# Residual LayerNorm after a dense product: block turns on VectorE and a Pool epilogue in place of TensorE transposes

**Trace summary.** One profiled execution on the slowest core, in us unless ns is written; L12 is line 12 of the kernel. 1 busy time (PEld: TensorE's weight loads), 2 busy tenths in 40 slices (PEclk: granted clock), 3 DMA queues, 4 the chain that ended last, 5 costly groups with the idle time before them and its releaser, 6 DMA issues.

```text
span 722.3 us, 8146 instructions
## 1 busy us (share of the span) xinstructions
PE 711.9 (99%) x3142; PEld 586.4 (81%) x3142; DVE 648.4 (90%) x597; ACT 516.5 (72%) x327; POOL 43.7 (6%) x20
## 2 busy tenths in 40 slices
PE   8999999999999999999999999999999999999995
PEld 5888888888888888888888888888888888888884
DVE  5879888888888889999999999999999999999995
ACT  6877777777777776767767777767776767776762
POOL 0112211111112200000000000000000000000000
PEclk9999999999999999999999999999999999999999
DMA  9999999999999999999999999999999999999980
GB/s 331 420 425 424 426 426 426 424 419 401 398 400 415 395 385 386 372 382 400 368 408 387 372 406 387 372 404 395 363 399 407 361 402 397 375 406 380 405 300 15
DMA packets 44966, 277.42 MB, mean 384 GB/s; under 512 B 5120, under 2 KB 5760, under 8 KB 13696
## 3 DMA queue, kind: packets, MB, share of 16 engines
q1 hardware_dynamic: 44784, 276.65, 96.3%
q10 hardware_dynamic: 144, 0.26, 0.1%
HBM read 272.70 MB, written 4.19 MB: 383 GB/s over the span
## 4 chain that ended last, share of the span: by engine, by line
PE 98%; DMA 1%; DVE 1%; ACT 0%; SPq 0%; issue 0%; DVEq 0%
PE sums L357 32%; PE sums L344 32%; PE sums L349 32%; PE turned L389 1%; DMA raw<-head_l 1%; DVE o_sb L314 0%; DVE z L271 0%; ACT yT L222 0%; ACT a_hi L212 0%; DVE stats L275 0%; SPq L174 0%; SPq L164 0%; DVE stats L280 0%; SPq L180 0%; DVEq L93 0%
## 5 line engine op out<-in xcount | busy, mean ns | idle before, releaser
L265 DVE TENSOR_TENSOR a_lo<-raw,a_hi 128x2048 fp32r<-128x2048 f32 (+2 forms) x276 | 590.6, 2160 | 61.4 <-ACT a_hi L212 59.7
L212 ACT ACTIVATE a_hi<-raw 128x2048 fp32r<-128x2048 f32 (+2 forms) x276 | 495.4, 1796 | 172.4 <-PE sums L349 158.3
L344 PE MATMUL sums<-a_hi,x_hi 128*128 128x512 f32 x1024 | 278.9, 392 | 1.3 <-ACT a_hi L212 1.3
L349 PE MATMUL sums<-a_lo,x_hi 128*128 128x512 f32 x1024 | 277.5, 391 | 0.0
L357 PE MATMUL sums<-a_hi,x_lo 128*128 128x512 f32 x1024 | 274.7, 390 | 0.0
L349 PEld LDWEIGHTS sums<-a_lo,x_hi 128*128 128x128 f32 x1024 | 192.7, 188 | 41.5 <-DVE a_lo L265 1.5
L344 PEld LDWEIGHTS sums<-a_hi,x_hi 128*128 128x128 f32 x1024 | 191.8, 189 | 41.9 <-ACT x_hi L233 1.1
L357 PEld LDWEIGHTS sums<-a_hi,x_lo 128*128 128x128 f32 x1024 | 192.8, 188 | 40.4
L254 POOL TENSOR_TENSOR x_lo<-x_sb,x_hi 128x512 fp32r<-128x512 f32 x16 | 43.5, 2719 | 208.7 <-ACT x_hi L203 208.7
L314 DVE TENSOR_SCALAR o_sb<-z,mean,rstd 128x128 f32<-128x128 f32 x64 | 17.8, 342 | 0.0
L227 ACT ACTIVATE root<-var 128x4 f32<-128x4 f32 x16 | 3.3, 206 | 20.0 <-DVE var L292 20.0
(11 more groups left out here) (17 smaller groups left out, 26.0 us busy)
## 6 DMA issues: line engine op xcount, KB each, us to landing
raw<-adj_l SPq DMA_DIRECT2D x244, 1024.0 KB, 7.7
raw<-adj_l SPq DMA_DIRECT2D x16, 512.0 KB, 12.2
raw<-head_l SPq DMA_DIRECT2D x15, 256.0 KB, 6.4
x_sb<-x_l SPq DMA_DIRECT2D x15, 256.0 KB, 8.8
out_l<-o_sb SPq DMA_DIRECT2D x15, 256.0 KB, 8.0
raw<-head_l ACTq DMA_DIRECT2D x1, 256.0 KB, 3.3
out_l<-o_sb SPq DMA_DIRECT2D x2, 128.0 KB, 1.7
x_sb<-x_l SPq DMA_DIRECT2D x1, 192.0 KB, 3.3
```

The lines of the kernel that those rows point to most:

```text
L212: act.activation(a_hi[:, t % HI, cs], raw[:, t % RAW, cs], ACT.Copy).then_inc(hi_made, 1)
L265: vec.tensor_tensor(a_lo[:, t % LO, cs], raw[:, t % RAW, cs], a_hi[:, t % HI, cs].bitcast(F32), ALU.subtract).then_inc(lo_made, 1)
L344: pe.matmul(sums[:, bank], x_hi[:, k * CHUNKS + c], a_hi[:, t % HI, c], start=(k == 0 and c == 0), stop=False)
L349: mm = pe.matmul(sums[:, bank], x_hi[:, k * CHUNKS + c], a_lo[:, t % LO, c], start=False, stop=(k == TPG - 1 and c == CHUNKS - 1))
```

**Timings so far.**

| what | us |
|---|---|
| median of 3 runs (lowest to highest) | 723.97 (723.86 to 724.6) |
| the profiled execution, its own time | 724.1 |
| its span, first to last instruction | 722.3 |
| TensorE busy in the span | 711.9 (99%) |
| VectorE busy | 648.4 (90%) |
| ScalarE busy | 516.5 (72%) |
| Pool busy | 43.7 (6%) |
| mean granted TensorE clock | 0.998 of full |

**Reference program.**

```python
def _layernorm(x, axis=-1, eps=1e-05):
    m = jnp.mean(x, axis=axis, keepdims=True)
    v = jnp.var(x, axis=axis, keepdims=True)
    return (x - m) / jnp.sqrt(v + eps)

hidden = x * W
out = _layernorm(x + adj @ hidden, axis=-1)
```

**Modification.** Groups 0 to 14 get another epilogue; group 15 keeps the old one.

- x is loaded a second time, in the transposed layout, 256 KB a group (`xT`, L234), and added on VectorE in one instruction that also applies W and reads the sums from PSUM (L397).
- VectorE transposes the 128 x 512 result in 32 x 32 blocks (L404). A partition then holds, for 16 rows ("strips"), a quarter of the row's features: 32 elements each.
- The sum over 32 elements is made by VectorE (L408), split in high and low part (ScalarE, VectorE) and joined over the four quarters by one matmul with 32 moving columns and the matrix `quarter` (L566); VectorE adds the two parts (L417): the mean.
- Pool subtracts the mean in place (L360), ScalarE squares (L300), VectorE sums (L421), and a second small matmul (L574) gives the variance; root and reciprocal follow as before, but on 128 x 16; Pool scales into `rows` (L368), which SyncE stores.
- x in row layout goes through a ring of four buffers instead of staying whole, and its reload waits for `x_lo` instead of `x_hi`.
- The steps lie at +3 to +17 after the group's start, the store at +24.

```diff
-COPY_AFTER = 2
-TURN_AFTER = 2
-STATS_AFTER = 4
-ROOT_AFTER = 6
-NORM_AFTER = 7
-STORE_AFTER = 16
+TURN_AFTER = 3
+SUM_AFTER = 4
+SPLIT_SUM_AFTER = 5
+MEAN_AFTER = 8
+SQUARE_AFTER = 10
+SQUARES_SUM_AFTER = 11
+SPLIT_SQUARES_AFTER = 12
+VAR_AFTER = 15
+ROOT_AFTER = 16
+FACTOR_AFTER = 17
+STORE_AFTER = 24
...
+            def load_residual(g):
+                if g >= RESID:
+                    sp.wait_ge(zT_made, g - RESID + 1)
+                sp.dma_start(x_res[:, g % RESID], xT[g]).then_inc(res_loaded[g % RESID], 16)
...
-            def copy_sums(g):
-                act.wait_ge(tile_used, last_tile(g) + 1)
...
+            def high_of_sums(g):
+                act.wait_ge(sum_made, g + 1)
...
+                act.activation(sum_parts[:, 0], sum_z[:, :], ACT.Copy).then_inc(sum_hi_made, 1)
+            def square(g):
+                act.wait_ge(z_centred, g + 1)
...
+                act.activation(squares[:, :, :], zs[:, g % ZRING], ACT.Square).then_inc(squared, 1)
...
+            def centre(g):
+                pool.wait_ge(mean_made, g + 1)
+                pool.tensor_tensor(zs[:, g % ZRING], zs[:, g % ZRING],
+                                   mean_z[:, :].unsqueeze(2).to_broadcast([P, STRIPS, SQUARE]),
+                                   ALU.subtract).then_inc(z_centred, 1)
+            def scale(g):
+                pool.wait_ge(rstd_step, 4 * (g + 1))
+                if g:
+                    pool.wait_ge(rows_stored, 16 * g)
+                pool.tensor_tensor(rows[:, :, :], zs[:, g % ZRING],
+                                   rstd_z[:, :].unsqueeze(2).to_broadcast([P, STRIPS, SQUARE]),
+                                   ALU.mult).then_inc(strips_made, 1)
...
+            def turn(g):
+                vec.wait_ge(tile_used, last_tile(g) + 1)
+                vec.wait_ge(res_loaded[g % RESID], 16 * (g // RESID + 1))
...
+                vec.scalar_tensor_tensor(out=zT[:, :], in0=sums[:, g % BANKS], scalar=w_sb[:, 0:1],
+                                         in1=x_res[:, g % RESID], op0=ALU.mult, op1=ALU.add)\
+                   .then_inc(zT_made, 1)
...
+                vec.transpose(zs[:, g % ZRING].rearrange("p a b -> p (a b)"), zT[:, :]).then_inc(z_turned, 1)
+            def sum_up(g):
+                vec.wait_ge(z_turned, g + 1)
+                vec.reduce_sum(sum_z[:, :], zs[:, g % ZRING], axis=mybir.AxisListType.X).then_inc(sum_made, 1)
...
+            def spread_sums(g):
...
+                pe.matmul(turned[:, 0, 0:2 * STRIPS], quarter_r[:, :], sum_parts[:, :, :], start=True, stop=True)\
+                  .then_inc(sums_spread, 1)
```

More of the change, by code:

```diff
@@ L22 @@
 LO = 3
-XSEMS = 4
+XRING = 4
+RESID = 2
+ZRING = 2
+SQUARE = 32
 BANKS = 7
@@ L124, in resnorm_program @@
         consts_loaded = sem("consts_loaded")
-        x_loaded = [sem(f"x_loaded{i}") for i in range(XSEMS)]
+        quarter_made = sem("quarter_made")
+        x_loaded = [sem(f"x_loaded{i}") for i in range(XRING)]
+        res_loaded = [sem(f"res_loaded{i}") for i in range(RESID)]
         first_loaded = [[sem(f"first_loaded{t}_{c}") for c in range(CHUNKS)] for t in range(FINE)]
@@ L238, in _, with low_of_x @@
                 split_tile(t)
-                for done in epilogue_of(t, COPY_AFTER):
-                    copy_sums(done)
+                if t == 4 * FIRST:
+                    make_quarter()
+                for done in epilogue_of(t, SPLIT_SUM_AFTER):
+                    high_of_sums(done)
+                for done in epilogue_of(t, SQUARE_AFTER):
+                    square(done)
+                for done in epilogue_of(t, SPLIT_SQUARES_AFTER):
+                    high_of_squares(done)
                 for done in epilogue_of(t, ROOT_AFTER):
                     take_root(done)
-            copy_sums(GROUPS - 1)
-            take_root(GROUPS - 1)
+            copy_last_sums()
+            take_last_root()
         @block.gpsimd
         def _(pool):
-            for k in range(TPG):
+            def low_of_x(k):
                 cs = slice(k * CHUNKS, (k + 1) * CHUNKS)
@@ new lines, in factor @@
+            def factor(g):
+                vec.wait_ge(root_z_made, g + 1)
+                vec.reciprocal(rstd0_z[:, :], root_z[:, :]).then_inc(rstd_step, 1)
+                vec.wait_ge(rstd_step, 4 * g + 1)
+                vec.scalar_tensor_tensor(out=newton_z[:, :], in0=rstd0_z[:, :], scalar=-0.5, in1=rstd0_z[:, :],
+                                         op0=ALU.mult, op1=ALU.mult).then_inc(rstd_step, 1)
+                vec.wait_ge(rstd_step, 4 * g + 2)
+                vec.tensor_tensor(newton_z[:, :], newton_z[:, :], var_z[:, :], ALU.mult).then_inc(rstd_step, 1)
+                vec.wait_ge(rstd_step, 4 * g + 3)
+                if g:
+                    vec.wait_ge(strips_made, g)
+                vec.scalar_tensor_tensor(out=rstd_z[:, :], in0=newton_z[:, :], scalar=1.5, in1=rstd0_z[:, :],
+                                         op0=ALU.add, op1=ALU.mult).then_inc(rstd_step, 1)
@@ L272, in residual, with last_rows @@
+            def last_rows():
+                vec.wait_ge(sums_turned, 1)
+                vec.tensor_tensor(z[:, :, :], turned[:, :, :], x_sb[:, (TPG - 1) % XRING],
                                   ALU.add).then_inc(vec_step, 1)
-                vec.wait_ge(vec_step, done + 1)
-                for b in range(BLOCKS // 2):
+                vec.wait_ge(vec_step, 1)
+                for b in range(BLOCKS):
                     vec.bn_stats(stats[:, b], z[:, b]).then_inc(vec_step, 1)
[L277 to L281, removed]
+                vec.wait_ge(vec_step, 1 + BLOCKS)
@@ L317, in _ @@
             vec.memset(x_lo[:, NC - CHUNKS:].bitcast(F32), 0.0).then_inc(zeros_made, 1)
[L318 to L322, removed]
+            for t in range(TILES + FACTOR_AFTER):
+                if t < TILES:
+                    split_tile(t)
+                for done in epilogue_of(t, TURN_AFTER):
+                    turn(done)
+                for done in epilogue_of(t, SUM_AFTER):
+                    sum_up(done)
+                for done in epilogue_of(t, SPLIT_SUM_AFTER):
+                    low_of_sums(done)
+                for done in epilogue_of(t, MEAN_AFTER):
+                    mean_of(done)
+                for done in epilogue_of(t, SQUARES_SUM_AFTER):
+                    sum_squares(done)
+                for done in epilogue_of(t, SPLIT_SQUARES_AFTER):
+                    low_of_squares(done)
+                for done in epilogue_of(t, VAR_AFTER):
                     variance(done)
-                for done in epilogue_of(t, NORM_AFTER):
+                for done in epilogue_of(t, FACTOR_AFTER):
                     factor(done)
[L326 to L331, removed]
+            last_rows()
         @block.tensor
@@ L397, in _ @@
                 products(t)
-                for done in epilogue_of(t, TURN_AFTER):
-                    turn(done)
-            turn(GROUPS - 1)
+                for done in epilogue_of(t, SPLIT_SUM_AFTER):
+                    spread_sums(done)
+                for done in epilogue_of(t, SPLIT_SQUARES_AFTER):
+                    spread_squares(done)
+            turn_last()
 def kernel(x, adj, L0_gnn_W):
@@ L416 @@
         "x_l": np.ascontiguousarray(np.asarray(x).reshape(chunks, P, f).transpose(1, 0, 2)),
+        "xT_l": np.ascontiguousarray(np.asarray(x).reshape(groups, ROWS, f)[:-1].transpose(0, 2, 1)),
         "head_l": np.stack([adj_t[g, k].transpose(1, 0, 2) for g, k in order[:FINE]]),
@@ L423 @@
     aps = [nc.dram_tensor(name, a.shape, F32, kind="ExternalInput").ap() for name, a in arrays.items()]
-    out = nc.dram_tensor("out_l", [groups, P, ROWS // P, f], F32, kind="ExternalOutput").ap()
+    out = nc.dram_tensor("out_l", [groups, P, ROWS], F32, kind="ExternalOutput").ap()
     resnorm_program(nc, *aps, out)
     r = run_bass_kernel_spmd(nc, [arrays], core_ids=[0])
-    return r.results[0]["out_l"].transpose(0, 2, 1, 3).reshape(n, f)
+    out_l = r.results[0]["out_l"]
+    strips = out_l[:-1].reshape(groups - 1, f // SQUARE, SQUARE, ROWS // SQUARE, SQUARE)
+    last = out_l[-1].reshape(P, ROWS // P, f).transpose(1, 0, 2).reshape(ROWS, f)
+    return np.concatenate([strips.transpose(0, 3, 2, 1, 4).reshape(n - ROWS, f), last])
```

187 lines of the change are left out of this document (141 added, 46 removed).

**Effect.** Change in run time: +0.51%.

| kernel | median us (lowest to highest, runs) | ratio to before, 95% interval |
|---|---|---|
| before | 723.92 (723.51 to 724.6, 6) | |
| changed | 727.5 (727.23 to 728.3, 6) | 1.0051 (1.004 to 1.0061) |

The account below looks back on a forecast made before the run. TensorE was taken as the bound, 720.5 us after its savings; VectorE, asking 28.3 us per ten tiles against 27.4, adds 9.1 us of waiting: 729.6, or 729.5 us as median, range 720 to 738.

Parts of the forecast that it names:

- TensorE's own time: Turns removed save 6.9 us and small matmuls add 3.3, so 724.1 becomes 720.5 us if TensorE stays the bound.
- nearest is a transpose: 0.11 us: Each of 30 small matmuls on TensorE priced like a transpose, 0.11 us: +3.3 us in all, ends 0 and 6.8.
- VectorE's own work: New epilogue on VectorE costs 3.8 us a group against 4.1 for the old, beside 22.1 us of splits.
- rival 3: Block transpose on VectorE takes two cycles an element, +0.6 us a group: 737.9 us; chance 0.10.
- Pool's hold: Each of two Pool instructions a group takes 1.0 us from VectorE, read from one `x_lo`; 2.0 us per ten tiles.
- the 3.3 given as a sign: Sign that the forecast is right: splits on VectorE stretched to about 3.3 us, one behind each Pool instruction.
- the extra of 0.58: Lower reading of Pool's cost: only the 0.58 us by which the split after `x_lo` lengthened; would give 720.4 us.
- ScalarE's wait: ScalarE's square waits for Pool's centring with the next split queued behind, leaving VectorE idle 0.4 us a group.
- the forecast's lead: VectorE's splits run ahead of TensorE's need by 2.5 us, subtracted from the total lost before TensorE waits.
- the missing first scaling: No scaling precedes the first centring, so 1.0 us is subtracted from the 12.6 us lost over 14 groups.
- What was taken as nothing: No cost counted for the transposed x loads (otherwise up to 15 x 0.6 us), SyncE's store wait or the x ring's wait.
- Rival 4: Pool never gets in between two VectorE splits, so centring waits until VectorE starves: about 763 us; chance 0.04.

Follow-up runs that it names:

- experiment 1: Changed kernel with both Pool operations, centring and scaling, moved to VectorE: 721.66 us, ratio 0.9966 to the kernel before.
- experiment 2: Changed kernel with Pool's two operations shrunk to 128 x 1 fills, centring and scaling left out, signals kept: 721.51 us, ratio 0.9965 to the kernel before.
- experiment 3: Changed kernel with Pool's two operations replaced by longer fills that read nothing, centring and scaling left out: 721.72 us, ratio 0.9968 to the kernel before.
- experiment 4: Changed kernel with the square and all steps after it one tile later: 723.86 us, ratio 0.9996 to the kernel before.
- experiment 5: Changed kernel with only the centring moved from Pool to VectorE, scaling still on Pool: 721.92 us, ratio 0.997 to the kernel before.
- experiment 9: Kernel before, plus two Pool subtractions of 128 x 512 a group that feed nothing, with two full streams: 730.33 us, ratio 1.0086.
- experiment 11: Kernel before, plus two Pool subtractions a group that feed nothing, second operand 16 elements spread over 32 columns each: 724.0 us, ratio 1.0.
- experiment 8: Experiment 1's kernel with transposed x loaded for the first two groups only, right residual of 13 groups left out: 721.61 us, ratio 0.9964 to the kernel before.
- experiment 10: Kernel before, plus four Pool subtractions a group that feed nothing, with two full streams: 738.98 us, ratio 1.0204.

**Why the prediction came near, and where it was off.**

**What bounds the kernel.** Right: TensorE's own time fell, if by 2.3 us and not 3.6, and it lost more by waiting for `a_lo`, and only behind the first four groups. The mechanism was the one forecast, in both its parts (experiments 1 to 5), and no rival's.

**TensorE's own time: two prices, one of them off.** The step "nearest is a transpose: 0.11 us" was too low: a small matmul costs 0.16 us, 4.8 us for 30 instead of 3.3. So the time with TensorE as the bound is 721.5 to 721.7 us (experiments 1 to 3), not 720.4; 721.9 would be the sum by 0.16.

**VectorE's own work.** Forecast 3.8 us a group, found 4.0. The add and the block transpose take 1.41 us (276.52 to 277.93) instead of 1.32, the reciprocal step 0.79 (483.93 to 484.72) instead of 0.68. By form:

```profile
L397 DVE SCALAR_TENSOR_TENSOR zT<-sums,w_sb,x_res 128x512 f32<-128x512 f32 x15 | 11.2, 746 | 0.0
L404 DVE STREAM_TRANSPOSE zs<-zT 128x512 f32<-128x512 f32 x15 | 10.7, 712 | 0.5
L421 DVE TENSOR_REDUCE sum_sq<-squares 128x16 f32<-128x512 f32 x15 | 10.2, 679 | 0.0
```

The transpose takes 712 ns where a 512-column form of L265 takes 690, not the 1.2 us of rival 3, which is excluded. The Trainium skill (Vector Engine (DVE) Microarchitecture Reference, The reshape front-end and per-opcode configuration) states one element per cycle per lane for it; the trace agrees as far as the transpose costs no more than another pass over as many columns.

**Pool's hold.** Forecast 1.0 us each from `x_lo`, found 0.75 and 0.85: the kind of term was right, the row was of another form. `x_lo` reads two full streams and held 1.0; centring and scaling read one and a spread operand, and experiments 9 and 11 show a difference of this size, 0.25 us. The splits behind Pool took 3.04 and 3.13 us, not the 3.3 given as a sign. The weighing was right in kind: by the extra of 0.58 alone the answer was 720.4, by the whole hold slower.

**ScalarE's wait.** Forecast 0.4 us a group, found 0.43, and moved away by one tile it is gone.

**The sum.** TensorE alone takes 27.5 us for ten tiles, VectorE's own work 22.1 + 4.0; that leaves 1.4, and Pool and ScalarE take 0.75 + 0.85 + 0.43 = 2.0. Measured are 28.14: 0.64 us lost a group, not 0.9. With the forecast's lead and the missing first scaling, 14 x 0.64 less 0.75 less 2.5 is 5.7 us; measured 727.5 less 721.7 is 5.8. The forecast had 9.1. So it was 1.3 us too low on TensorE's own time and 3.3 too high on the waiting. That the total is only 2 us off is in part luck, since the two cancel. The mis-sized terms are the small matmul and Pool's hold.

**What was taken as nothing.** The second load of x: nothing (experiment 8). The store and the x ring show in no wait of TensorE.

**Rival 4**, that Pool never gets in between two splits, didn't occur here: centring and scaling ran at the first boundary in every group. But experiments 9 and 10 show that it isn't an empty worry: with two full streams Pool was passed over, in 9 by one split.

**What to carry to other kernels.**

Before moving elementwise work from a full engine to Pool, look at what one Pool instruction does to the other engine's instruction beside it: here it took 0.75 to 0.85 us of VectorE for work that VectorE does itself in 0.6 to 0.7, so the move was worth nothing, and the hand-over put a wait in front of a third engine on top. And count a wait by what is queued behind it: the square's wait cost 0.43 us a group only because the next split stood behind it, and one tile of distance removed it. When an engine is within a few per cent of the bound, price every new piece against the idle time of one period, not against its busy share in the page.

**What the runs showed of the hardware that wasn't expected.**

- The hold of a Pool instruction on VectorE changes with the form of its operands: 0.90 us with two full streams of 128 x 512, 0.65 with one operand spread from 16 elements, at the same place (the Newton step, 1.06 and 0.81 us). Pool's own time differs by as much, 1.29 and 1.05 us.
- Pool isn't always served in order of issue. With two full streams an instruction issued 0.17 us after a split had begun was passed by the next split and took 5.47 us, in twelve groups running of experiment 9, and in experiment 10 one took 9.87:

```profile
554.90 9.87 POOL L264 TENSOR_TENSOR spare<-x_sb 128x512 f32<-128x512 f32 x1 [5.94 <-DVE a_lo L277]
```

  The Trainium skill (SBUF — State Buffer, Who interferes with whom) says "Issue order, not op shape, decides who blocks." Taken by the times at which the profile has the instructions start, these rows differ, and the measurement decides. All Pool instructions with a spread operand took at most 3.10 us, so they were served at the first boundary; but so were those with two full streams at the other place (3.31 us). What decides stays open.
- A small matmul between large ones costs 0.16 us, a second one right behind it 0.087, so two in one place are cheaper than two apart (0.25 against 0.32 us).
